# Cosine cross-attention on one core: two heads on the two row halves of TensorE, context statistics moved into the attention stage, squares and normalising moved to GpSimd

### What does this kernel compute?

```python
def _L0_xattn_ref(x, context, ...):
    xn = layer_norm(x, ln_in_g, ln_in_b)
    cn = layer_norm(context, ln_ctx_g, ln_ctx_b)
    q = xn @ Wq                               # (8, 112, 1024)
    k, v = jnp.split(cn @ Wkv, 2, axis=-1)    # (8, 375, 1024) each
    q, k, v = (split_heads(q), split_heads(k), split_heads(v))
    k = jnp.concatenate([k, nk], axis=2)      # one learned key and value more: 376
    v = jnp.concatenate([v, nv], axis=2)
    q = l2_normalize(q) * q_scale
    k = l2_normalize(k) * k_scale
    attn = jax.nn.softmax(jnp.einsum('bhid,bhkd->bhik', q, k) * 8.0, axis=-1)
    out = jnp.einsum('bhik,bhkd->bhid', attn, v)
    return layer_norm(out.transpose(0, 2, 1, 3).reshape(B, N, 1024) @ Wo, ln_out_g, ln_out_b)
...
x = x + jnp.tanh(g_xattn[0]) * _L0_xattn_ref(_layernorm(x), ctx_1024, ...)
```

### What was edited?

The cosine attention gets a function of its own, unrolled over 32 groups of four heads (and four closing steps). The scores of two heads contract over 64 rows each, one head on rows 0 to 63 and one on 64 to 127; the masked double layout of the queries is gone. All four score banks belong to one group, and a group's scores wait for the exponentials of the whole group before. `context_stats` is removed: each batch's mean and variance are taken from the rows that the stage loads anyway, now into two buffers. GpSimd squares the tokens (ScalarE did), normalises context rows and queries and widens the inverse sums (VectorE did). The copies of the turned probabilities are split between ScalarE and VectorE. The clearing of two DRAM buffers is issued by SyncE after the third context load, where ScalarE issued it at the start of the stage.

```diff
-def attention(nc, core, tag, kind, A, x, gate, xn, xnT, before, out=None, clear=(), prefetch=None):
+def cosine64(nc, core, tag, A, xnT, before, out, clear):
...
+    TURN, OUT, PIECE = 4, 5, (6, 7)
...
+    places = [["c0", "c1", "q0", "q1", "k0", "k1"], ["k2", "k3", "k4", "k5"], ["v0", "v1", "R0", "v2", "R1", "v3"],
+              ["v4", "O0", "v5", "a0", "a1"] + [f"t{i}" for i in range(8)]]
...
-            context_stats(nc, core, tag, A, cmv, crs)
...
         @block.sync
         def _(sp):
             for n in range(B):
...
+                if n >= 2:
+                    sp.wait_ge(cn_ready, n - 1)
+                sp.dma_start(cx[:, n % 2, :, :], A["ctx"][n].rearrange("(t p) d -> p t d", p=KT)).then_inc(ctx_ready[n % 2], 16)
+                if n == 2:
+                    for to, src in clear:
+                        sp.dma_start(to, src).then_inc(zeroed, 16)
...
+            def normal(n):
+                pool.wait_ge(norm_ready, n + 1)
...
+                for t in range(3):
+                    last = g_.tensor_scalar(cn[:, t, :], cx[:, n % 2, t, :], cmv[:, n % 2, t, 0:1], inv_norm[:, 4 * H + t:4 * H + t + 1], ALU.subtract, ALU.mult)
+                last.then_inc(cn_ready, 1)
+
+            normal(0)
...
+                for j in range(8):
+                    rows, tokens = tokens_of(j)
+                    pool.wait_ge(tok_ready, 8 * n + j + 1)
+                    if 8 * n + j >= 4:
+                        pool.wait_ge(summed, 8 * n + j - 3)
+                    g_.tensor_tensor(sq[0:rows, j % 4, :], tokens, tokens, ALU.mult).then_inc(sq_ready, 1)
+                pool.wait_ge(norm_ready, n + 2)
+                q_rows = q_tok[:].rearrange("p (h d) -> p h d", d=HD)
+                g_.tensor_tensor(q_rows, q_rows, bcast(inv_norm[0:TQ, 0:H], 2, HD), ALU.mult).then_inc(q_scaled, 1)
+                if n + 1 < B:
+                    normal(n + 1)
...
+                    g_.tensor_copy(inv_wide[:], bcast(inv[:], 2, HD)).then_inc(wide_ready, 1)
...
+            def scores(i):
...
+                if i:
+                    pe.wait_ge(exped, 4 * i)
+                for j in range(4):
+                    rows = slice(64 * (j % 2), 64 * (j % 2) + 64)
+                    last = nc.tensor.matmul(ps[0:TQ, j, 0:NK], qT[p][rows, 2 * g + j // 2, :], kT[p][rows, 2 * g + j // 2, :], start=True, stop=True)
+                    if j % 2:
+                        last.then_inc(scored, 1)
...
+            def turn(i, j):
...
+                if j in (1, 2):
+                    pe.wait_ge(copied_act, 2 * i + j)
+                elif at:
+                    pe.wait_ge(copied_dve, 2 * i + (1 if j == 3 else 0))
...
+            for i in range(STEPS):
+                todo = pieces(i)
+                if i < GROUPS_ALL:
+                    scores(i)
+                for j in range(4):
+                    if 1 <= i <= GROUPS_ALL:
+                        turn(i - 1, j)
+                    if j == 2 and 2 <= i <= GROUPS_ALL + 1:
+                        values(i - 2)
+                    for name, n in todo[j:j + 1]:
+                        piece(name, n)
+                for name, n in todo[4:]:
+                    piece(name, n)
...
+            def square_roots(k):
+                act.wait_ge(var_ready, min(k + 1, B))
+                if k:
+                    act.wait_ge(floor_ready, k)
+                at = slice(0 if k else 4 * H, 4 * H + 3)
+                nc.scalar.activation(root[:, at], floored[:, at], ACT.Sqrt).then_inc(root_ready, 1)
...
+                elif name[0] == "v":
...
+                    if i == 0:
+                        square_roots(n + 1)
...
+            def context(n):
...
+                for t in range(3):
+                    v_.bn_stats(stats[:, p, t, :], cx[:, p, t, :]).then_inc(stats_ready, 1)
+                for t in range(3):
+                    dve.wait_ge(stats_ready, 3 * n + t + 1)
+                    v_.bn_aggr(cmv[:, p, t, :], stats[:, p, t, :]).then_inc(mv_ready, 1)
...
+                if name[0] == "v":
...
+                        total(n, 6)
+                        total(n, 7)
+                        dve.wait_ge(summed, 8 * n + 8)
+                        v_.tensor_scalar(floored[:, 0:4 * H], ss[:], 1e-24, None, ALU.max).then_inc(floor_ready, 1)
+                    if i == 1:
+                        inverse_norms(n + 1)
```

More of the change, by code:

```diff
@@ new lines, in cosine64, with pieces @@
+    HD, G, GROUPS_ALL, INNER, NK = 64, 4, 4 * B, 1024, CK + 1
+    TURN, OUT, PIECE = 4, 5, (6, 7)
+    ROWS = (KT, KT, KT + 1)
+    first = ["c0", "c1", "q0", "q1"] + [f"k{i}" for i in range(6)] + [f"v{i}" for i in range(6)] + ["a0", "a1"] + [f"t{i}" for i in range(8)]
+    places = [["c0", "c1", "q0", "q1", "k0", "k1"], ["k2", "k3", "k4", "k5"], ["v0", "v1", "R0", "v2", "R1", "v3"],
+              ["v4", "O0", "v5", "a0", "a1"] + [f"t{i}" for i in range(8)]]
+    def pieces(i):
+        n, out_ = i // G, []
+        for name in places[i % G]:
+            m = n - 1 if name[0] in "RO" else n + 1
+            if 0 <= m < B:
+                out_.append((name, m))
+        return out_
@@ new lines, in cosine64, with tokens_of @@
+    STEPS = GROUPS_ALL + G
+    order = [(name, 0) for name in first] + [p for i in range(STEPS) for p in pieces(i)]
+    number = {p: k for k, p in enumerate(order)}
+    bank_of = lambda p: number[p] % 2
+    reads = lambda p: number[p] // 2 + 1
+    with ExitStack() as c:
+        sb = lambda name, shape, t=FP32: c.enter_context(nc.sbuf_tensor(f"{tag}_{name}", shape, t))
+        sem = lambda name: core["phases"].sem(f"{tag}_{name}")
+        wo, mask = sb("wo", [P, 8, D]), sb("mask", [P, 1])
+        wq, wk, wv = sb("wq", [P, KD, INNER]), sb("wk", [P, KD, INNER]), sb("wv", [P, KD, INNER])
+        qk_gain, head_gain = sb("qk_gain", [P, 2]), sb("head_gain", [P, 1])
+        ctx_gain, ctx_offset = sb("ctx_gain", [P, KD]), sb("ctx_offset", [P, KD])
+        ss, inv_norm = sb("ss", [KT, 4 * H]), sb("inv_norm", [KT, 4 * H + 3])
+        kT = [sb(f"kT{p}", [P, 8, NK]) for p in range(2)]
+        v = [sb(f"v{p}", [KT + 1, 3, INNER]) for p in range(2)]
+        loads = [(w[:], A[name].rearrange("(k p) n -> p k n", p=P)) for w, name in ((wq, "wq"), (wk, "wk"), (wv, "wv"))]
+        loads += [(wo[:], A["wo"].rearrange("(s p) n -> p s n", p=P)), (mask[:], A["mask"]),
+                  (qk_gain[:, 0:1], A["q_scale"]), (qk_gain[:, 1:2], A["k_scale"]),
+                  (ctx_gain[:], A["ctx_gain"]), (ctx_offset[:], A["ctx_offset"])]
+        loads += [(t[KT:KT + 1, 2, :].rearrange("p (h d) -> p h d", h=H), bcast(A["null_v"], 1, H)) for t in v]
+        core["phases"].ask(tag, loads, [ss[:]])
+        before()
+        null_row(nc, core, tag, A, kT, head_gain, mask, qk_gain, HD, sb)
+        cx, cn, cT = sb("cx", [KT, 2, 3, D]), sb("cn", [KT, 3, D]), sb("cT", [P, KD, CK])
+        stats, cmv = sb("stats", [KT, 2, 3, 6]), sb("cmv", [KT, 2, 3, 2])
+        floored, root = sb("floored", [KT, 4 * H + 3]), sb("root", [KT, 4 * H + 3])
+        k_tok, q_tok, sq = sb("k_tok", [KT, 3, INNER]), sb("q_tok", [TQ, INNER]), sb("sq", [KT, 4, BANK])
+        qT = [sb(f"qT{p}", [P, 8, TQ]) for p in range(2)]
+        probs, probsT = sb("probs", [TQ, 8, NK]), sb("probsT", [KT + 1, 8, 3 * TQ])
+        nmax, sums, inv = sb("nmax", [TQ, 8, 4]), sb("sums", [TQ, 2, H]), sb("inv", [TQ, H])
+        inv_wide = sb("inv_wide", [TQ, H, HD])
+        heads_raw, headsT = sb("heads_raw", [P, 2, 4 * TQ]), sb("headsT", [P, 2, 4 * TQ])
+        scored, max_ready, exped, turned = sem("scored"), sem("max_ready"), sem("exped"), sem("turned")
+        copied_act, copied_dve, heads_ready, heads_copied = sem("copied_act"), sem("copied_dve"), sem("heads_ready"), sem("heads_copied")
+        piece_ready, piece_read = sem("piece_ready"), [sem("piece_read_0"), sem("piece_read_1")]
+        ctx_ready, stats_ready, mv_ready, cn_ready = [sem("ctx_ready_0"), sem("ctx_ready_1")], sem("stats_ready"), sem("mv_ready"), sem("cn_ready")
+        tok_ready, sq_ready, summed, norm_ready = sem("tok_ready"), sem("sq_ready"), sem("summed"), sem("norm_ready")
+        var_ready, floor_ready, root_ready = sem("var_ready"), sem("floor_ready"), sem("root_ready")
+        q_scaled, k_scaled, inv_ready, wide_ready, zeroed = sem("q_scaled"), sem("k_scaled"), sem("inv_ready"), sem("wide_ready"), sem("zeroed")
+        block = core["phases"].block(c)
+        def tokens_of(j):
+            if j < 2:
+                return TQ, q_tok[:, j * BANK:(j + 1) * BANK]
+            t, half = divmod(j - 2, 2)
+            return KT, k_tok[:, t, half * BANK:(half + 1) * BANK]
@@ L498, in _ @@
+            sp.wait_ge(zeroed, 16 * len(clear))
         @block.gpsimd
         def _(pool):
[L500 to L535 removed]
@@ L613, in piece @@
-                last.then_inc(piece_ready, 1)
-            def transposes(a, k):
-                pe.wait_ge(probs_ready, a + 1)
-                if not (isinstance(a, int) and a < PTS):
-                    pe.wait_ge(pT_copied, a + 1 - PTS)
```

(273 more changed lines are left out.)

592 lines of the change are left out of this document (42 added, 550 removed).

### Where does the old version spend its time?

The page is one execution under the profiler, slowest core; times in us unless marked ns, Lnnn a source line. Parts: engine busy times, 40 slices in busy tenths (PEclk is TensorE's granted clock), DMA queues, the critical chain, the costliest instruction groups (busy, mean ns, idle before and its releaser), DMA issues. The chain is left out here.

```text
span 2107.4 us, 33509 instructions
## 1 busy us (share of the span) xinstructions
PE 1736.1 (82%) x12058; PEld 1248.1 (59%) x12058; DVE 1175.9 (56%) x2272; ACT 806.9 (38%) x1847; POOL 269.7 (13%) x308
## 2 busy tenths in 40 slices
PE   0399999999585929996899999996886895599977
PEld 0145566666364616664788888885664564366654
DVE  3356666665665254665666666665675223455552
ACT  1144444454171315663333333333663121155540
POOL 0000000000001012000222223221110101222210
PEclk7699999999896868997999999997997798599995
DMA  4200000000311111000111111112332301100000
GB/s 148 94 8 8 9 8 7 7 0 0 131 58 29 55 53 34 20 13 22 50 49 41 40 40 40 41 39 71 111 105 74 138 28 39 50 23 16 9 10 18
DMA packets 71294, 91.47 MB, mean 43 GB/s; under 512 B 9670, under 2 KB 61640, under 8 KB 71116
## 3 DMA queue, kind: packets, MB, share of 16 engines
q1 hardware_dynamic: 69548, 82.60, 12.7%
q0 software_dynamic: 1536, 3.67, 0.5%
q10 hardware_dynamic: 96, 3.67, 0.5%
HBM read 83.50 MB, written 10.09 MB: 44 GB/s over the span
## 5 line engine op out<-in xcount | busy, mean ns | idle before, releaser
L1336 DVE TENSOR_REDUCE a_nmax<-ps 112x2 f32<-112x750 f32 x192 | 171.2, 933 | 115.2 <-PE ps L1170 72.9
L1257 ACT ACTIVATE a_probs<-ps,a_nmax 112x375 f32<-112x375 f32 x384 | 188.8, 590 | 15.8 <-DVE a_nmax L1336 15.8
L1187 PEld LDWEIGHTS ps<-ident,a_probs 112*125 112x125 f32 x1152 | 145.1, 190 | 66.0 <-issue 45.4
L1927 PE MATMUL ps<-e_x_high,e_w_high 128*114 128x448 f32 (+1 forms) x432 | 160.8, 372 | 23.9 <-DVE e_down_low L2052 14.5
L1187 PE MATMUL ps<-ident,a_probs 112*125 112x112 f32 x1152 | 172.6, 286 | 1.1 <-ACT a_probs L1257 1.1
L1928 PE MATMUL ps<-e_x_low,e_w_high 128*114 128x448 f32 (+1 forms) x432 | 159.2, 368 | 0.0
L1929 PE MATMUL ps<-e_x_high,e_w_low 128*114 128x448 f32 (+1 forms) x432 | 159.1, 368 | 0.0
L222 PE MATMUL ps<-ident,xn 112*128 112x112 f32 x144 | 29.2, 397 | 148.2 <-DVE xn L182 136.7
L1986 ACT ACTIVATE e_sig<-ps 114x448 f32<-114x448 f32 (+1 forms) x108 | 58.6, 542 | 217.1 <-PE ps L1929 217.1
L1264 ACT ACTIVATE a_probsT<-ps 125x336 f32<-125x336 f32 x192 | 76.3, 448 | 138.2 <-PE ps L1187 138.2
L2026 DVE TENSOR_TENSOR e_gated<-ps,e_sig 114x448 f32<-114x448 f32 (+1 forms) x108 | 67.0, 620 | 106.9 <-ACT e_sig L1986 106.9
(11 more groups left out here) (364 smaller groups left out, 3624.1 us busy)
## 6 DMA issues: line engine op xcount, KB each, us to landing
e_w<-in_L_ffn_W SPq DMA_DIRECT2D x16, 1024.0 KB, 10.0
e_w_loaded<-in_L_ffn_W SPq DMA_DIRECT2D x36, 341.0 KB
e_w<-in_L_ffn_w SPq DMA_DIRECT2D x16, 512.0 KB, 8.5
a_cT<-in_ctxT SPq DMA_DIRECT2D x16, 375.0 KB, 3.0
e_down_loaded<-in_L_ffn_W SPq DMA_DIRECT2D x18, 228.0 KB
sorted_x<-in_zeros ACTq DMA_DIRECT2D x2, 1792.0 KB, 12.4
e_x_tile<-sorted_x SPq DMA_DIRECT2D x14, 256.0 KB, 2.9
sorted_y<-e_o_tile SPq DMA_DIRECT2D x28, 128.0 KB, 1.7
```

Source lines behind the costliest of these rows:

```text
L1187: last = nc.tensor.transpose(ps[0:KT, TURN[at % 2], t * TQ:(t + 1) * TQ], probs[:, at % 8, t * KT:(t + 1) * KT], ident[0:TQ, 0:TQ])
L1257: nc.scalar.activation(probs[:, (4 * i + j) % 8, :], ps[0:TQ, j, 0:CK], ACT.Exp, bias=nmax[:, i % 8, j:j + 1]).then_inc(exped, 1)
L1336: nc.vector.tensor_reduce(nmax[:, i % 8, 2 * pair:2 * pair + 2], ps[0:TQ, 2 * pair:2 * pair + 2, 0:CK], AX.X, ALU.max, negate=True).then_i ...
L1927: nc.tensor.matmul(out, left[0], right[0], start=start, stop=False)
```

### What were the times without the change?

| | before |
|---|---|
| time, median of 3 | 2106.35 us |
| profiled execution, its time / its span | 2109.53 / 2107.4 us |
| mean granted TensorE clock | 0.899 of full speed |
| TensorE busy | 1736.1 us (82%) |
| VectorE busy | 1175.9 us (56%) |
| ScalarE busy | 806.9 us (38%) |
| GpSimd busy | 269.7 us (13%) |

### What happened to the run time?

New time over old: 0.9932, so faster.

The changed kernel takes 2091.79 us (median of four runs, 2090.05 to 2092.14) against 2106.39 us for the kernel before in the same session: ratio 0.9932, 95% interval 0.9911 to 0.9952. It is faster by 14.6 us, or 0.7%. The forecast was 2042 us.

The account below looks back on a forecast made before the run. TensorE was taken to bound the attention stage. From 2106 us, 37 for the opening and 40 for the scores came off and 12 for new stalls went on: 2041, predicted as 2042, 8 times in 10 between 2015 and 2078.

Parts of the forecast that it names:

- The opening: Before the attention stage: two waits of TensorE, 42.8 us, vanish and about 6 us come back; gain about 37 us.
- The scores on row halves: Attention scores, 107.2 us over eight batches: two heads side by side take a foursome's time; 47 us less, counted as 40.
- New stalls: Attention batches: key transposes wait on ScalarE's copies, groups on the previous group's exponentials; charged 1.5 us a batch, 12 us.
- the chain from the last square over the sums and the root to the copy of the first value piece: In each batch, must finish before ScalarE copies v0; nearly fits TensorE's work; slower case stalls TensorE 6 us a batch.
- GpSimd's speed: GpSimd's token squares in the attention stage: 1855 ns for 682 columns, so about 1.4 us for a square of 512.
- VectorE and ScalarE stay well under 55 us a batch: Attention batches: both engines' load stays well under TensorE's 55 us, so moving work between them buys little.

### Why was the prediction right in its direction and wrong in its size?

The forecast was 2042 us (its terms add up to 2041), between 2015 and 2078; the kernel took 2091.79. The stage works through each batch's 16 heads in four groups of four.

The main cause of the outcome: the change frees TensorE by about 75 us and gets 14.6. About 60 us come back as lost time in the stage. Half of it arises in the third group of each batch, where roots, reciprocals and key scalings stand, in the program order of ScalarE and VectorE, ahead of copies for which TensorE waits. With nothing but these instructions moved half a group later the kernel took 2061.45 us instead of 2091.79. The cause of the other half stays open.

- **The opening, forecast at 37 us: right.** The forecast took away the statistics stage's wait for the context and the second wait for the first batch's rows, less 6 us for what came in. TensorE's first transposes of the context start at 49.85 us instead of 84.92: 35.1 us.
- **The scores on row halves, forecast at 40 us: right in size, in part by luck.** Counted in the traces from each TensorE start to the next, the scores took 10.84 us of a batch before and take 5.80 now: 5.04 us, 40 in eight batches. The forecast expected the records to fall by 47 us and took 40 as a round figure for their overlap; they fell by 58.5 (107.2 to 48.7). With the scores put back on all 128 rows the changed kernel took 2131.57 us, 39.8 more, but that sum has other parts. Four heads take 1.45 us to the next instruction, on full rows 2.52 in that run. Of this 1.07 us the third group passed on only 0.25, while the fourth lost 2.4, as the wider query layout held up the key transposes. The Trainium skill, page "TensorEngine Tiling (Array Packing)", section "Theoretical Speedup", gives up to a factor of two for a contraction of 64 or less; 2.52 / 1.45 = 1.7 agrees.
- **New stalls, forecast at 1.5 us a batch and 12 us in all: the step that failed.** By difference they are 35.1 + 40 - 14.6 = 60 us; in the middle batches 57.48 us instead of 54.98 - 5.04, which is 7.5 us a batch. The 1.5 us were not worked out from any row. The forecast did name the chain from the last square over the sums and the root to the copy of the first value piece, and said that TensorE's work in between nearly fits. What it left out is that an engine which waits also holds up everything behind the wait. In the batch from 249 to 307 us ScalarE stood 2.33 us for the sums, loaded a table for 1.28 us, and only then made the copy that TensorE's next transposes needed: a wait of 1.49 us. VectorE made the next such copy only after the reciprocal and 4.07 us of key scalings: 1.90 us more. When the chain moved, the third group fell from 16.47 us (18.1 in two batches) to 12.56 in the six middle batches, and from 14.97 to 11.26 in the first.
- **Half-speed clock after the stall: not in the forecast.** In two of the six middle batches the third group took 18.1 us instead of 16.47. The windows of one show TensorE nearly idle, then granted half its clock:

```profile
224.00:226.00 2.00, 0.10 (x1) 0.10 (x1) 2.00 (x3) 1.68 (x7) 2.00 (x2) 0.95 0.00 0
226.00:228.00 2.00, 2.00 (x5) 1.33 (x6) 1.49 (x3) 0.00 (x0) 2.00 (x3) 0.50 0.00 0
228.00:230.00 2.00, 2.00 (x7) 0.81 (x5) 0.53 (x1) 0.14 (x1) 1.62 (x1) 0.69 0.00 0
```

  The granted 0.50 is the 1.2 GHz level. That is 1.6 us more for the batch; with the chain moved, no middle batch of the profiled execution shows it.
- **GpSimd's speed: too pessimistic, and not the point.** The forecast put a square of 512 columns at 1.4 us; it took 1.04. In the same batch the last square ended at 275.35, while VectorE, busy with the group's maxima, came to the last two sums only at 276.68. With the squares and the normalising back on ScalarE and VectorE the kernel took 2080.36 us, so GpSimd's share of the loss is 11 us net. Its cost in the stage was in running beside VectorE: with GpSimd's normalising held until VectorE had scaled the keys the kernel took 2075.41 us, 16.4 less. But this too acts through the order: with the chain moved the two still ran side by side, as slowly (4.07 us for two key scalings, 2.94 for the queries), and the fourth group, where they then stood, took 16.93 us with them as without.
- **"VectorE and ScalarE stay well under 55 us a batch": true, and no protection.** They are busy 31.6 and 24.7 us of 57.5. The busy share says nothing on the order in which an engine reaches the instruction that another one needs.

Open: with the chain moved a batch still takes 53.57 us, where 54.98 less 5.04 for the scores would be 49.94. Counted from start to start, it sits in TensorE's transposes: those of keys, context, queries, probabilities and inverse sums take 14.3 us of a batch, where they took 10.4 before. The largest part is the eight key tiles (4.41 us instead of 2.85), now in a row and at the pace of two banks' round trips. But two edits there (two copying engines; another order of pieces) won nothing, at 2092.62 and 2093.51 us, so why the transposes are slower is not shown.

### What carries over to other kernels?

Before moving work off an idle-looking engine or shortening the bounding one, write down for each in-order engine what stands ahead of the instruction that frees the bounding engine's next buffer; a long dependent chain belongs behind such copies, not in front of them. An engine at half load can still hold up the one at full load, and a faster bounding engine has less work left to cover such waits. When two engines' instructions both read SBUF on a shared path, look for one shape with two durations in the trace before blaming the slower engine.

### What did the runs show of the hardware?

- VectorE's product of two SBUF tiles (125 x 1024, fp32) takes 1220 ns alone and up to 2926 beside a GpSimd product (112 x 1024) that takes 1902 ns alone and 2941 beside it. Begun 0.04 us apart (280.47 and 280.51), they ended at about 283.4 both. The Trainium skill, page "SBUF — State Buffer", section "Who interferes with whom", says that a VectorE instruction with two SBUF inputs contends with a GpSimd instruction that reads SBUF. The trace agrees. The page calls this sharing an exclusive lock; in the records here neither kept its own time, and the pair took 2.98 us, a little less than the sum of the two alone, 1.22 + 1.90 = 3.12 us.
- GpSimd's subtract-and-multiply of 256 columns with two per-partition scalars took 1207 ns at best and 1654 on the mean (1219 on the mean where it was held until VectorE had scaled the keys), more than its square of 512 columns (1041 ns); VectorE did the former in 409 ns in the run with GpSimd's part undone.
- A second engine for PSUM copies did not speed a run of transposes through two banks: a tile came every 0.56 us with one copying engine, and with two every 0.59 us, half the round trip of a bank (1.18 us).
